# A fused attention block: the gates' scans reordered, the projection begun at step 10

## What was changed

In MIDDLE the order of items is now the next batch's four first-gate tiles and then the second gate's four, instead of one second-gate tile, four first-gate, three second-gate. The front of item 0 is no longer run in the tail of the pass (or prologue) before, but in step 0, in LAST too. The projections' 20 steps begin at step 10 instead of 12, so that steps 30 and 31 have none, and the copy of the first value unit moves from behind the steps to step 29. The second-gate items behind the first are spread at four steps each.

```diff
--- before.py
+++ after.py
@@ -61,7 +61,6 @@
 
 Item = namedtuple("Item", "k second ct front first steps inverse end")
 PARTS = 4
-HOISTED = -1
 
 
 def items_of(stage):
@@ -69,19 +68,20 @@
         order = [(0, ct) for ct in range(NT)]
         plan = [(0, 0, 0, 0, 0)] * NT
     elif stage == MIDDLE:
-        order = [(1, 0)] + [(0, ct) for ct in range(NT)] + [(1, ct) for ct in range(1, NT)]
-        plan = [(HOISTED, 0, 2, 2, 3), (0, 2, 2, 4, 5), (2, 4, 2, 6, 7), (4, 6, 2, 8, 9),
-                (7, 8, 2, 10, 11), (9, 10, 4, 14, 16), (16, 17, 2, 19, 21), (24, 25, 2, 27, 29)]
+        order = [(0, ct) for ct in range(NT)] + [(1, ct) for ct in range(NT)]
+        plan = [(0, 0, 2, 2, 3), (1, 2, 2, 4, 5), (3, 4, 2, 6, 7), (5, 6, 2, 8, 9),
+                (9, 10, 4, 14, 15), (14, 15, 4, 19, 20), (19, 20, 4, 24, 25), (24, 25, 4, 29, 30)]
     else:
         order = [(1, ct) for ct in range(NT)]
-        plan = [(HOISTED, 0, 2, 2, 3), (0, 2, 2, 4, 5), (2, 4, 2, 6, 7), (7, 8, 2, 10, 11)]
+        plan = [(0, 0, 2, 2, 3), (1, 2, 2, 4, 5), (3, 4, 2, 6, 7), (7, 8, 2, 10, 11)]
     return [Item(k, second, ct, *plan[k]) for k, (second, ct) in enumerate(order)]
 
 
 ITEMS = [items_of(stage) for stage in range(3)]
 ITEMS_FIRST, ITEMS_MIDDLE = len(ITEMS[FIRST]), len(ITEMS[MIDDLE])
 
-QK_STEP = G * STEPS - (G + 1) * HALF
+QK_STEP = 10
+V_END = QK_STEP + (G + 1) * HALF
 QK_QUARTERS = HALF
@@ -125,7 +125,7 @@
             for step in range(STEPS):
                 now = g * STEPS + step
                 if stage == MIDDLE and now >= QK_STEP:
-                    if step % HALF == 0:
+                    if now < V_END and (now - QK_STEP) % HALF == 0:
                         g_next = (now - QK_STEP) // HALF
                         uses.append((("qk", g_next) if g_next < G else ("v", 0), turn))
                     uses.append((("scores", now), 1 - turn))
@@ -157,7 +157,6 @@
         uses += [("setup", k) for k in range(2)]
         for g in range(2):
             uses += [("scores", g * SM_N + i) for i in range(SM_N)] + [("maxima", g)]
-        uses.append(("next", 0))
     else:
         for g in range(G):
             for step in range(STEPS):
@@ -168,7 +167,7 @@
                     uses.append(("maxima", g + 1))
             uses.append(("splat", g))
         if stage == MIDDLE:
-            uses += [("scores", (G + 1) * SM_N + i) for i in range(SM_N)] + [("maxima", G + 1), ("next", 0)]
+            uses += [("scores", (G + 1) * SM_N + i) for i in range(SM_N)] + [("maxima", G + 1)]
         uses += [("out", o) for o in range(NT)]
     return [(use, n % 2) for n, use in enumerate(uses)]
 
@@ -422,7 +421,7 @@
                 ahead = stage == MIDDLE
                 at = (b, stage)
                 for g in range(G):
-                    for item in ITEMS[stage][1:]:
+                    for item in ITEMS[stage]:
 
                         if max(ITEMS[stage][max(item.k - 2, 0)].front, 0) // STEPS == g:
                             load_item(at, item)
@@ -536,10 +533,6 @@
                     turn_tile(at, ("x", item.k), x_in[:, item.ct % 2], x_in_full[item.ct % 2],
                               batch_of(at, item) * (8 * NT) + 16 * (item.ct // 2 + 1))
                 turn_f(at, item, at, ("f", item.k))
-
-            def turn_first(b, place):
-
-                turn_f((b, MIDDLE), ITEMS[MIDDLE][0], place, ("next", 0))
 
             def project_qk(b, g, at, quarter):
 
@@ -717,12 +710,12 @@
                             mix_values(b, g, s - 1, at)
                         for i in tiles[2:4]:
                             score_tile(b, g + 1, i, at)
-                        if ahead and now >= QK_STEP:
-                            g_next = (now - QK_STEP) // HALF
+                        if ahead and QK_STEP <= now < V_END:
+                            g_next, quarter = divmod(now - QK_STEP, HALF)
                             if g_next < G:
-                                project_qk(b + 1, g_next, at, s % HALF)
+                                project_qk(b + 1, g_next, at, quarter)
                             else:
-                                project_v(b + 1, 0, at, products=range(2 * (s % HALF), 2 * (s % HALF) + 2))
+                                project_v(b + 1, 0, at, products=range(2 * quarter, 2 * quarter + 2))
                         for i in tiles[4:]:
                             score_tile(b, g + 1, i, at)
                     mix_values(b, g, STEPS - 1, at)
@@ -741,7 +734,6 @@
                     project_v(b + 1, 1, at, lambda n: next_tile(NT * NT + n))
                     turn_maxima(b, G + 1, at)
                     splat_values(b + 1, at)
-                    turn_first(b + 1, at)
                 else:
                     project_out(b, at)
                 feed_forward(b, at)
@@ -950,8 +941,10 @@
                         for item in ITEMS[stage]:
                             if item.first + (item.steps - 1) // 2 == now:
                                 scan_scale(at, item)
-                        if ahead and now >= QK_STEP and s % HALF == HALF - 1 and now < G * STEPS - 1:
+                        if ahead and QK_STEP <= now < V_END - 1 and (now - QK_STEP) % HALF == HALF - 1:
                             copy_qk(b + 1, (now - QK_STEP) // HALF, at)
+                        if ahead and now == V_END - 1:
+                            copy_v(b + 1, 0, at)
                     m = b * G + g
                     act.wait_ge(mixed, m * STEPS + STEPS)
                     for pr in range(PAIRS):
@@ -959,7 +952,6 @@
                     act.wait_ge(sum_logged, m * PAIRS + PAIRS)
                     nc.scalar.activation(recip[:], recip[:], ACT.Exp, scale=-1.0).then_inc(sum_inv, 1)
                 if ahead:
-                    copy_v(b + 1, 0, at)
                     affinities(b + 1, 0, at)
                     affinities(b + 1, 1, at)
                 if not ahead:
@@ -968,7 +960,6 @@
                 if ahead:
                     copy_v(b + 1, 1, at)
                     splat_values(b + 1, at)
-                    scan_front((b + 1, MIDDLE), ITEMS[MIDDLE][0], scratch_use(at, "next"))
                 for o in range(NT):
                     use = scratch_use(at, "out", o)
                     act.wait_ge(use.full, use.before + 1)
```

More of the change, by code:

```diff
@@ L437, in body @@
                     move_max(b, G + 1)
-                    load_item((b + 1, MIDDLE), ITEMS[MIDDLE][0])
             move_stack(0, 0)
@@ L442, in _ @@
             load_res(0, 0)
-            load_item((0, MIDDLE), ITEMS[MIDDLE][0])
             move_max(0, 0)
@@ L797, in _ @@
             turn_maxima(0, 1, at)
-            turn_first(0, at)
             with pe.Fori(0, B - 1) as b:
@@ L998, in _ @@
             splat_values(0, at)
-            scan_front((0, MIDDLE), ITEMS[MIDDLE][0], scratch_use(at, "next"))
             with act.Fori(0, B - 1) as b:
```

## The program it belongs to

```python
def wkv(r, k, v, w, u, time_emb):           # both gates: k = v = fside, own w and u
    decay = exp(-exp(w)) * (0.5 + 0.5 * tf)
    ek = exp(min(k, 30)); ekv = ek * v
    nf, df = scan(a * decay + ekv), scan(b * decay + ek)      # over tokens, forward
    nb, db = the same, in reverse
    num, den = nf + nb - ekv + euk * v, df + db - ek + euk
    return sigmoid(r) * (num / max(den, 1e-8)) * (0.8 + 0.2 * tf)

h = wkv(x, fside, fside, w1, u1, cond)
q, k, v = h @ Wq, h @ Wk, h @ Wv            # 16 heads of 32
std = (softmax(q @ k.T / sqrt(32)) @ v) @ Wo
dgsa = normalised splat affinities of q and k, times v, @ Wo
x = x + (1 - blend) * std + blend * dgsa
x = x + wkv(x, fside, fside, w2, u2, cond) @ binarized(W).T + bias
```

## Where the time went without the edit

| what | value |
|---|---|
| time before, median of 3 (range) | 898.5 us (896.5 to 898.61) |
| the profiled execution: time, its span | 897.7 us, 896.0 us |
| busy: TensorE, VectorE, ScalarE, GpSimd | 715.4, 614.7, 425.6, 82.9 us |
| granted TensorE clock, mean | 0.901 |
| mean of an item's VectorE operations from 342.3 to 408 us: L1124, L1126, L1132, L1135, L1138, L1140, L1143, L1146, L1147, L1161 | 0.855, 1.172, 1.395, 1.201, 1.210, 1.198, 0.666, 0.428, 0.684, 0.744 us |
| the same, of L1130 (first gate only) | 0.416 us |

### Profiler output for the unedited kernel

The page is one execution under the profiler, slowest core; times in us unless marked ns, Lnnn a source line. Parts: engine busy times, 40 slices in busy tenths (PEclk is TensorE's granted clock), DMA queues, the critical chain, the costliest instruction groups (busy, mean ns, idle before and its releaser), DMA issues. The chain is left out here.

```text
span 896.0 us, 9540 instructions
## 1 busy us (share of the span) xinstructions
PE 715.4 (80%) x2874; PEld 314.4 (35%) x2874; DVE 614.7 (69%) x887; ACT 425.6 (48%) x593; POOL 82.9 (9%) x67
## 2 busy tenths in 40 slices
PE   1469776659999997469999898658999998469896
PEld 1224332214433553123334345213344355123344
DVE  3997647996765567997666455998657556886414
ACT  2633326654453335663653434753645342664442
POOL 3220001220000000220000000222000000110000
PEclk9979987679999999668999999676999999879999
DMA  5504203031131213130330313130302312132002
GB/s 147 195 0 114 51 5 91 24 82 42 31 71 30 78 48 95 33 94 0 70 71 0 94 47 93 47 82 12 71 18 53 77 40 59 36 71 52 20 25 58
DMA packets 64456, 52.13 MB, mean 58 GB/s; under 512 B 8240, under 2 KB 49456, under 8 KB 64432
## 3 DMA queue, kind: packets, MB, share of 16 engines
q1 hardware_dynamic: 55984, 47.64, 20.6%
q10 hardware_dynamic: 8448, 4.20, 1.6%
HBM read 22.33 MB, written 4.19 MB: 30 GB/s over the span
## 5 line engine op out<-in xcount | busy, mean ns | idle before, releaser
L1221 DVE TENSOR_REDUCE maxima<-scratch 128x1 f32<-128x512 f32 x256 | 167.7, 687 | 82.8 <-PE scratch L607 80.1
L636 PE MATMUL mix<-probs,v_sb 128*32 128x512 f32 x512 | 159.5, 709 | 76.8 <-ACT probs L945 67.3
L945 ACT ACTIVATE probs<-unit 128x1024 f32<-128x1024 f32 x128 | 128.9, 1019 | 127.2 <-PE unit L624 120.1
L639 PE MATMUL mix<-probs,sum_w 128*32 128x512 f32 x512 | 159.4, 709 | 0.0
L607 PE MATMUL scratch<-stack 96*128 96x512 f32 x256 | 130.7, 561 | 17.2 <-DVE maxima L1221 15.8
L624 PE MATMUL unit<-stack 97*128 97x512 f32 x256 | 118.2, 550 | 3.9 <-ACT probs L945 3.9
L495 POOL TENSOR_TENSOR num<-num,eu 128x512 f32<-128x512 f32 x32 | 47.2, 1476 | 564.2 <-DVE eu L1147 564.2
L607 PEld LDWEIGHTS scratch<-stack 96*128 96x128 f32 x256 | 51.2, 203 | 98.5 <-DVE maxima L1221 68.6
L624 PEld LDWEIGHTS unit<-stack 97*128 97x128 f32 x256 | 49.7, 214 | 86.1 <-issue 69.9
L636 PEld LDWEIGHTS mix<-probs,v_sb 128*32 128x32 f32 x512 | 20.2, 116 | 133.3 <-ACT probs L945 87.5
L564 PE MATMUL unit<-wv_sb,h 128*128 128x512 f32 x128 | 65.7, 610 | 1.2 <-ACT sign_t L996 1.2
(11 more groups left out here) (180 smaller groups left out, 1062.8 us busy)
## 6 DMA issues: line engine op xcount, KB each, us to landing
stack<-parts SPq DMA_DIRECT2D x192, 128.0 KB, 2.5
f_in<-in_fside_BxSxS SPq DMA_DIRECT2D x32, 256.0 KB, 2.9
x_in<-in_x SPq DMA_DIRECT2D x16, 256.0 KB, 3.2
x_res<-in_x SPq DMA_DIRECT2D x16, 256.0 KB, 2.8
out<-x ACTq DMA_DIRECT2D x16, 256.0 KB, 2.3
probs<-in_L_ffn_weight SPq DMA_DIRECT2D x1, 1024.0 KB, 5.6
wq_sb<-in_L_attn_Wq SPq DMA_DIRECT2D x1, 1024.0 KB, 7.7
wk_sb<-in_L_attn_Wk SPq DMA_DIRECT2D x1, 1024.0 KB, 9.7
```

The source lines that it names most:

```text
L636: nc.tensor.matmul(mix[pr][D * j:D * j + D, :], v_sb[:, t, D * h:D * h + D], probs[:, slot(g, s), j, :], start=(t == 0), stop=(t == NT - 1))
L639: mm = nc.tensor.matmul(mix[pr][D * (2 + j):D * (3 + j), :], sum_w[:], probs[:, slot(g, s), j, :], start=(t == 0), stop=(t == NT - 1))
L945: nc.scalar.activation(probs[:, slot(g, s)], use.mem[:], ACT.Exp, scale=SCALE).then_inc(use.free, 1)
L1221: nc.vector.tensor_reduce(maxima[:, g % 2, i:i + 1], use.mem[:], AX.X, ALU.max).then_inc(use.free, 1)
```

## Forecast, written ahead of the run

VectorE was to bound each pass up to about 408 us, TensorE after; 12 us earlier less 5.5 leaves 6, plus 1.97, less 3: 5 us for each of three passes, less 5 in the last batch, 10 in all: 888 us (877 to 901).

## On the chip

Change in run time: +1.4%.

| | before | after |
|---|---|---|
| time, median (range), 4 runs each | 898.4 us (896.5 to 898.6) | 910.8 us (908.6 to 912.7) |
| ratio, 95% interval | | 1.0144 (1.0121 to 1.0166) |
| profiled execution: time, span | 897.7, 896.0 us | 911.5, 909.8 us |
| busy TensorE, VectorE, ScalarE | 715.4, 614.7, 425.6 us | 720.2, 614.2, 423.2 us |
| granted clock, mean | 0.901 | 0.902 |

The change made the kernel 1.4% slower; the prediction said 888 us.

What follows compares the result with a forecast made beforehand.

Steps and rivals of the forecast that it cites:

- way to the other side: Second stretch: scans between maxima hold both score banks, TensorE waits over 1 us in some eight steps; 905 us, slower 0.20.
- The gate was ready earlier: First stretch of a pass: 17.7 us leave VectorE, 5.8 come back, so the projection's gate is ready about 12 us earlier.
- two more steps: Steps 10 and 11, until now hidden under VectorE, are paid in the TensorE stretch: 5.5 us of TensorE work.
- crowding: Second stretch: moved scans meet maxima on VectorE in steps 20 to 22 and 27 to 28; 3 us lost.
- The late start: Start of a pass: first scan work waits for ScalarE's exponentials, 5.8 us; last batch starts its first scan some 5 us later.
- the value copy off the path: Seam to the tail: the value copy no longer holds the forms, 1.97 us gained.

## Review

### Why the prediction was wrong

The prediction was 888 us, in a range of 877 to 901; the kernel took 910.8, against 898.4 before.

**The main cause.** The new plan puts two fronts (the transposes of an item's input and their three readings by ScalarE) into steps 14 and 19, in which TensorE also writes four score tiles. Fronts and tiles share two scratch banks. ScalarE reads the front only after the other work of its step, so TensorE's second tile waits for the bank, 4.9 us in step 14 and 3.3 in step 19 of the second pass, 24.7 us over six places, and all that TensorE has to do behind that tile waits with it. The changed kernel with only these two fronts moved out, to steps 10 and 18, took 870.15 us: 40.6 us less. The kernel before with two of its fronts moved into such steps, and nothing else, took 918.7 us against 896.75: 21.9 us more. Both ways round the main cause is shown.

**Why 24.7 us of waits cost 40.6.** After each such wait the granted clock was between 0.53 and 0.60 for some 6 us, where without the wait it was 1.00; in the second pass the same work took 6.05 us instead of 3.74 behind the longer wait and 6.44 instead of 3.75 behind the shorter. Over six places that is about 15 us, an estimate, and with the waits about 40. TensorE had been idle for 4.9 or 3.3 us before the fall; the clock's two levels are 1.2 and 2.4 GHz. The Trainium skill says of this, in "TensorE: Matmul & The Clock Gate", Part 1, "What's actually happening", that a gate halves the array's clock according to how busy it has been lately. By that rule a wait can cost more than its length, and the trace agrees: 2.3 us more behind the wait of 4.9 us.

**The step that failed.** The prediction moved the items' scans and compared them with the maxima on VectorE, but not where their fronts landed. The price of two fronts in steps with score tiles, 24.7 us of waits and the slow clock behind them, was not in its sum at all. It held the score banks to be a matter between TensorE and VectorE: its way to the other side was scans delaying maxima, 905 us. Right was that the two banks are the danger; wrong was the holder. With the scans left among the maxima and the fronts out, the waits of score tiles for maxima between the second pass's first projection and its step 31 were 1.5 us. The row to look for was the list of steps with score tiles beside the list of fronts: before, they had no step in common. The Trainium skill states, in the same page's Part 2, "Step-by-step: what each phase is for", that products keep their program order and only weight loads are pulled ahead. The trace agrees: mixes whose operands were ready stood behind the blocked tile and ran from 423.83 us, right behind it.

**What was right.** The gate was ready earlier as forecast, even more: the first projection came 48.6 us after the pass's start instead of 64.0, 15.4 us earlier where 12 was forecast (13.5 in the kernel with the two fronts moved out). The longer stretch from there to step 31, forecast at 5.5 us for two more steps and 3 for crowding, was 7.5 us in that kernel (88.3 us against 80.8).

**What was sized too high or too low.** The late start, that is the first item's front in step 0 and no longer in the tail before it, was priced at 5.8 us a pass and 5 us in the last batch. VectorE did idle 5.79 us there. But the kernel before without the item run ahead, and with the value copy at the end of step 31, took 894.4 us against 896.75: its steps 0 to 31 took 8.2 us more over three passes, and those of the last batch 1.4 us, while the tails took 10.3 us less. The price overlooked a wait that was there already: before, VectorE did the first two scans early and then stood 3.21 us before the third, waiting for ScalarE, so that the third scan moved by only 2.0 us against the pass's start, from 4.0 to 6.0. About 2 us of a tail is the value copy off the path, as forecast; without it the late start would have cost some 4 us in all, an estimate. In two of the three tails another 1.7 us is the clock: the eight value products of the splats took 5.39 us there before and 3.70 in the other kernel, with the same work around them; what made the clock fall there in the kernel before was not tried. If this is left out too, the late start would have cost some 7 us, an estimate, where 22 were forecast over three passes and the last batch. With the fronts out of the way the change did gain more than forecast: 26.6 us, where 10 was forecast for the change as it stood. In the profiled executions it was 27.4 us: 17.2 in steps 0 to 31 of the three passes (9 forecast), 10.9 in the tails (6 forecast) and 2.0 ahead of the first pass, less 2.7 in the last batch (5 forecast).

**Begin at step 10.** Put back to 12, with the two fronts out, the kernel took 878.3 us instead of 870.15. The early begin is a part of these 8.2 us and not all: with the later begin a tile in step 11 waited again for a front, the one now in step 10, 3.9 us in all and with a clock of 0.60 behind the longest. So which steps a front may stand in depends on what TensorE does between it and the tiles.

### What to carry to other kernels

When work is moved to other steps of a schedule, list for every shared buffer who holds it in each step, who gives it back, and what lies in that engine's order before the giving back; a reader that is late blocks the writer's whole order. A change whose total is a small loss can be a gain and a larger loss: here moving two numbers of a plan turned +1.4% into -3.0%. A wait on TensorE that lasts for microseconds should be priced by its length and by the granted clock behind it. Before a new wait is priced, look for one that is there already and would hide it: here a wait of VectorE of 3.21 us that was there already took up most of the late start, which moved the third scan by 2.0 us and not by 5.8.

### What was not expected of the hardware

Behind a wait of 3.3 us the granted clock was 0.56 over 6.44 us, in which TensorE was busy without a gap; there the penalty was no smaller than behind the wait of 4.9 us (0.60 over 6.05 us). Four projection products took 3.28 us there and 1.88 us at full clock. Shorter waits did not act alike: in the kernel before with two fronts moved into tile steps, three waits of 2.1 us were followed by the same kind of work in 6.51, 5.25 and 3.75 us, at a clock of 0.55, 0.69 and 1.00. What decides between them was not tried.
